# A graph layer on one core: edge tiles of 127 edges in place of 128

**Trace summary.** One profiled execution on the slowest core, in us unless ns is written; L12 is line 12 of the kernel. 1 busy time (PEld: TensorE's weight loads), 2 busy tenths in 40 slices (PEclk: granted clock), 3 DMA queues, 4 the chain that ended last, 5 costly groups with the idle time before them and its releaser, 6 DMA issues.

```text
span 2115.6 us, 33329 instructions
## 1 busy us (share of the span) xinstructions
PE 1705.8 (81%) x7409; PEld 1466.4 (69%) x7409; DVE 1240.9 (59%) x3737; ACT 367.5 (17%) x617; POOL 1579.9 (75%) x1681
## 2 busy tenths in 40 slices
PE   1499999988888878888888888888887878888886
PEld 0378787866677766777767776666776667766676
DVE  6666666655555565555555555555555555555553
ACT  6322222111111111111111111111111111111110
POOL 7777777777777777777777777777777777777774
PEclk9999999988888878888888888888888888888887
DMA  8622222222222222222222222222222222222221
GB/s 221 193 60 61 61 59 63 59 60 60 60 61 58 58 58 61 60 58 59 60 60 60 59 59 60 60 60 60 58 60 60 60 60 59 58 60 61 60 60 35
DMA packets 100575, 140.45 MB, mean 66 GB/s; under 512 B 37327, under 2 KB 72425, under 8 KB 99024
## 3 DMA queue, kind: packets, MB, share of 16 engines
q0 software_dynamic: 53216, 109.04, 20.1%
q1 hardware_dynamic: 47344, 31.25, 5.0%
HBM read 126.54 MB, written 13.68 MB: 66 GB/s over the span
## 4 chain that ended last, share of the span: by engine, by line
POOL 39%; PE 26%; issue 20%; DMA 7%; DVE 4%; DVEq 3%; ACT 1%; POOLq 0%; ACTq 0%
POOL G L418 36%; PE mix L807 13%; PE prod L829 13%; DMA G<-h_table,idx 7%; POOL X_early L397 3%; DVE agg L678 2%; DVE onehot L656 2%; DVEq L668 1%; ACT idx L545 1%; DVEq L678 0%; DVEq L676 0%; POOLq L424 0%; ACTq L545 0%; DMA src_i<-in_src_dram 0%; DVEq L656 0%
## 5 line engine op out<-in xcount | busy, mean ns | idle before, releaser
L418 POOL DMA_INDIRECT G<-h_table,idx x1598 | 1513.0, 947 | 488.8 <-issue 457.8
L829 PE MATMUL prod<-onehot,G 128*128 128x208 f32 x3322 | 1074.8, 413 | 343.7 <-DVE agg L678 170.4
L678 DVE TENSOR_TENSOR agg<-prod,agg 128x208 f32 x1661 | 620.1, 373 | 821.8 <-PE prod L829 755.4
L829 PEld LDWEIGHTS prod<-onehot,G 128*128 128x128 f32 x3322 | 598.3, 224 | 575.8 <-DVE onehot L656 389.3
L807 PEld LDWEIGHTS mix<-W,agg 128*128 128x128 f32 x3552 | 878.7, 312 | 5.4
L807 PE MATMUL mix<-W,agg 128*128 128x128 f32 x3552 | 874.0, 376 | 0.0
L656 DVE TENSOR_SCALAR onehot<-keys_iota,key_t 128x208 f32<-128x208 f32 x1661 | 697.1, 420 | 0.2
L545 ACT ACTIVATE idx<-src_t 128x8 int32 (+1 forms) x220 | 45.7, 208 | 1275.0 <-PE prod L829 1274.9
L527 ACT ACTIVATE agg<-zeros 128x2256 f32<-128x2256 f32 x109 | 226.2, 2075 | 0.0
L522 ACT ACTIVATE out_sb<-mix 128x128 f32<-128x128 f32 x111 | 30.8, 278 | 415.4 <-PE mix L807 415.4
L397 POOL DMA_INDIRECT X_early<-in_x_dram,src_t x63 | 61.6, 977 | 22.3 <-issue 18.9
(11 more groups left out here) (72 smaller groups left out, 99.7 us busy)
## 6 DMA issues: line engine op xcount, KB each, us to landing
G<-h_table,idx POOLq DMA_INDIRECT x1598, 2.5
x_t<-in_x_dram SPq DMA_DIRECT2D x110, 64.0 KB, 1.8
out_dram<-out_sb SPq DMA_DIRECT2D x110, 64.0 KB
xh<-in_x_dram SPq DMA_DIRECT2D x5, 1024.0 KB, 10.8
h_table<-xh SPq DMA_DIRECT2D x5, 1024.0 KB
xh<-in_x_dram SPq DMA_DIRECT2D x1, 1088.0 KB, 20.2
h_table<-xh SPq DMA_DIRECT2D x1, 1088.0 KB
X_early<-in_x_dram,src_t POOLq DMA_INDIRECT x63, 5.8
```

The costliest lines, as they stand in the source:

```text
L418: pool.indirect_dma_start(G[:, j, :], None, h_dram[:, :], bass.IndirectOffsetOnAxis(ap=idx[:, j:j + 1], axis=0)).then_inc(gathered[j], 16)
L678: dve.tensor_tensor(w, prod[j % AHEAD][:, 0:KEYS], w, ALU.add).then_inc(prod_free, 1)
L829: pe.matmul(prod[j % AHEAD][:, 0:KEYS], G[:, j, :], onehot[:, j % AHEAD, :], start=True, stop=True).then_inc(prod_ready, 1)
```

**Starting point.**

- measured time: 2114.43 us, median of 2 runs (2113.08 to 2115.77)
- profiled execution: span 2115.6 us
- TensorE matmul busy: 1705.8 us (81%)
- GpSimd busy: 1579.9 us (75%)
- VectorE busy: 1240.9 us (59%)
- ScalarE busy: 367.5 us (17%)
- mean granted TensorE clock: 0.861 of full speed
- gathers from the table: 1598, at 947 ns each

**Task.**

```python
h = jnp.maximum(_layernorm(x, axis=-1), 0.0)      # x: 12500 x 128
W = jnp.einsum('rb,bio->rio', w_comp, weight)     # 16 relations, 128 x 128 each
h = jnp.einsum('ni,rio->rno', h, W)
msg = h[edge_type_16, src]                        # 212500 edges, sorted by dst
node_repr = jax.ops.segment_sum(msg, dst, num_segments=12500) + h_bias
return x + node_repr
```

**Patch.** A tile holds EP = 127 edges, one to a partition, and the 128th partition is left out of the gather, the one-hot matrix and the contraction. There are 1674 tiles in place of 1661, in 14 blocks in place of 13, and 112 groups in place of 111: 111 full ones, an odd number, and a last one of 9 tiles in place of 11. The two buffers of the group loops therefore end on the other parity. The output buffer now lies in the space of the weights that were loaded at the start.

```diff
     P = 128
+    EP = 127
...
-    TILES = -(-E // P)
+    TILES = -(-E // EP)
...
-        src_i = sb("src_i", [P, BLOCKS, P], I32)
+        src_i = sb("src_i", [P, BLOCKS, EP], I32)
...
-        wt = sb("wt", [Q * B, D, DQ])
+        w_space = sb("w_space", [P, D, DQ])
+        wt = w_space[0:Q * B, :, :]
+        out_sb = w_space[:, 0:2 * D // DQ, :].rearrange("p (t a) b -> p t (a b)", t=2)
...
-                pool.indirect_dma_start(X_early[:, e, :], None, x[:, :],
-                                        bass.IndirectOffsetOnAxis(ap=src_t[:, t:t + 1], axis=0)
+                pool.indirect_dma_start(X_early[0:EP, e, :], None, x[:, :],
+                                        bass.IndirectOffsetOnAxis(ap=src_t[0:EP, t:t + 1], axis=0)
...
-                    pool.indirect_dma_start(G[:, j, :], None, h_dram[:, :],
-                                            bass.IndirectOffsetOnAxis(ap=idx[:, j:j + 1], axis=0)
+                    pool.indirect_dma_start(G[0:EP, j, :], None, h_dram[:, :],
+                                            bass.IndirectOffsetOnAxis(ap=idx[0:EP, j:j + 1], axis=0)
                                             ).then_inc(gathered[j], 16)
...
-                dve.tensor_scalar(onehot[:, slot, :], keys_iota[:, :, 0:R], key_t[:, bass.ds(t, 1)], None,
+                dve.tensor_scalar(onehot[0:EP, slot, :], keys_iota[0:EP, :, 0:R], key_t[0:EP, bass.ds(t, 1)], None,
                                   ALU.is_equal).then_inc(onehot_ready, 1)
...
-                    pe.matmul(prod[j % AHEAD][:, 0:KEYS], G[:, j, :], onehot[:, j % AHEAD, :],
+                    pe.matmul(prod[j % AHEAD][:, 0:KEYS], G[0:EP, j, :], onehot[0:EP, j % AHEAD, :],
                               start=True, stop=True).then_inc(prod_ready, 1)
...
-            products(FULL - 1, TG, False, mix_full(FULL - 2, 0))
+            products(FULL - 2, TG, False, mix_full(FULL - 3, 0))
+            products(FULL - 1, TG, False, mix_full(FULL - 2, 1))
```

More of the change, by code:

```diff
@@ L47, in gnn_kernel @@
     EARLY_CH = 9
-    assert FULL % 2 == 0 and EARLY_GROUPS % 2 == 1 and EARLY % EARLY_CH == 0
-    RUNS = ((1, EARLY_GROUPS - 1, True), (EARLY_GROUPS, FULL - 1 - EARLY_GROUPS, False))
+    assert FULL % 2 == 1 and EARLY_GROUPS % 2 == 1 and EARLY % EARLY_CH == 0
+    RUNS = ((1, EARLY_GROUPS - 1, True), (EARLY_GROUPS, FULL - 2 - EARLY_GROUPS, False))
     MIX_FROM = 2
@@ L74, in gnn_kernel @@
     STAT_ROWS = ROWS + 1 + EARLY
-    FB = (BLOCKS - 1) * P * P
-    TAIL_T = (E - FB) // P
-    TAIL_E = E - FB - TAIL_T * P
+    FB = (BLOCKS - 1) * P * EP
+    TAIL_T = (E - FB) // EP
+    TAIL_E = E - FB - TAIL_T * EP
     h_dram = nc.dram_tensor("h_table", (N, D), F32).ap()
@@ L100, in gnn_kernel @@
         eps_c = sb("eps_c", [P, 1])
-        src_i = sb("src_i", [P, BLOCKS, P], I32)
[L103 to L107, removed]
+        src_i = sb("src_i", [P, BLOCKS, EP], I32)
+        dst_i = sb("dst_i", [P, BLOCKS, EP], I32)
+        nxt_i = sb("nxt_i", [P, BLOCKS, EP], I32)
+        typ_i = sb("typ_i", [P, BLOCKS, EP], I32)
+        rel = sb("rel", [P, BLOCKS, EP])
+        key = sb("key", [P, BLOCKS, EP])
         src_t = sb("src_t", [P, BLOCKS * P + TG], I32)
@@ L136, in gnn_kernel @@
         x_last = sb("x_last", [P, D])
-        out_sb = sb("out_sb", [P, 2, D])
         excess = sb("excess", [P, 5])
@@ L247, in edge_loads @@
             eng.dma_start(tile[:, block:BLOCKS - 1, :],
-                          a[block * P * P:FB].rearrange("(b p e) -> p b e", p=P, e=P)).then_inc(done, 16)
+                          a[block * P * EP:FB].rearrange("(b p e) -> p b e", p=P, e=EP)).then_inc(done, 16)
             eng.dma_start(tile[0:TAIL_T, BLOCKS - 1, :],
-                          a[FB:FB + TAIL_T * P].rearrange("(p e) -> p e", e=P)).then_inc(done, 16)
+                          a[FB:FB + TAIL_T * EP].rearrange("(p e) -> p e", e=EP)).then_inc(done, 16)
             eng.dma_start(tile[TAIL_T:TAIL_T + 1, BLOCKS - 1, 0:TAIL_E - skip],
-                          a[FB + TAIL_T * P:E - skip].rearrange("(p e) -> p e", p=1)).then_inc(done, 16)
+                          a[FB + TAIL_T * EP:E - skip].rearrange("(p e) -> p e", p=1)).then_inc(done, 16)
         def x_chunk(c):
@@ L268, in norm_chunk @@
                 a = ROWS + 1 + k * EARLY_CH
-                return P, a, a + EARLY_CH, lambda r: X_early[:, r - ROWS - 1, :], early_in[k], 16 * EARLY_CH
+                return EP, a, a + EARLY_CH, lambda r: X_early[0:EP, r - ROWS - 1, :], early_in[k], 16 * EARLY_CH
             if c == TABLE_CH - 1:
@@ L289, in general_tiles @@
             with eng.Fori(0, TILES - 1) as t:
-                tile(t, P)
+                tile(t, EP)
             tile(TILES - 1, TAIL_E)
@@ L294, in _ @@
         def _(sp):
-            sp.dma_start(src_i[:, 0:4, :], src[0:4 * P * P].rearrange("(b p e) -> p b e", p=P, e=P)
+            sp.dma_start(src_i[:, 0:4, :], src[0:4 * P * EP].rearrange("(b p e) -> p b e", p=P, e=EP)
                          ).then_inc(src_first_in, 16)
@@ L301, in _ @@
             edge_loads(sp, etype, typ_i, typ_in)
-            sp.dma_start(first_i[0:FULL, 0:TG], dst[0:FULL * TG * P].rearrange(
-                "(g i e) -> g i e", i=TG, e=P)[:, :, 0], allow_slow_non_contiguous=True).then_inc(first_in, 16)
-            sp.dma_start(first_i[0:FULL, TG:TG + 1], dst[TG * P:TG * P * FULL + 1:TG * P].rearrange(
+            sp.dma_start(first_i[0:FULL, 0:TG], dst[0:FULL * TG * EP].rearrange(
+                "(g i e) -> g i e", i=TG, e=EP)[:, :, 0], allow_slow_non_contiguous=True).then_inc(first_in, 16)
+            sp.dma_start(first_i[0:FULL, TG:TG + 1], dst[TG * EP:TG * EP * FULL + 1:TG * EP].rearrange(
                 "(g i) -> g i", i=1), allow_slow_non_contiguous=True).then_inc(first_in, 16)
-            sp.dma_start(first_i[FULL:GROUPS, 0:LAST_TILES], dst[FULL * TG * P:E:P].rearrange(
+            sp.dma_start(first_i[FULL:GROUPS, 0:LAST_TILES], dst[FULL * TG * EP:E:EP].rearrange(
                 "(g i) -> g i", g=1), allow_slow_non_contiguous=True).then_inc(first_in, 16)
-            sp.dma_start(last_i[:, :], dst[FULL * TG * P:FULL * TG * P + 1].partition_broadcast(P)
+            sp.dma_start(last_i[:, :], dst[FULL * TG * EP:FULL * TG * EP + 1].partition_broadcast(P)
                           ).then_inc(last_in, 16)
@@ L335, in _, with rows_of @@
             sp.wait_ge(rows_in, 32)
-            with sp.Fori(0, FULL // 2) as gg:
-                for par in range(2):
-                    g = gg * 2 + par
+            def rows_of(g, par):
                     base = sp.value_load(base_row[0:1, bass.ds(g, 1)], min_val=0, max_val=N - P)
@@ L347, in _ @@
                     sp.sem_inc(out_free, 1)
+            with sp.Fori(0, FULL // 2) as gg:
+                for par in range(2):
+                    rows_of(gg * 2 + par, par)
+            rows_of(FULL - 1, 0)
             with general_path(sp):
@@ L360, in tile @@
                 def tile(t, n):
-                    edges = bass.ds(t * P, n)
+                    edges = bass.ds(t * EP, n)
                     for col, a in ((dst_col, dst), (src_col, src), (typ_col, etype)):
@@ L430, in _ @@
             pool.indirect_dma_start(out[:, :], bass.IndirectOffsetOnAxis(ap=last_idx[:, 0:1], axis=0),
-                                    out_sb[:, 0, :], None, bounds_check=N - 1,
+                                    out_sb[:, 1, :], None, bounds_check=N - 1,
                                     oob_is_err=False).then_inc(last_stored, 16)
@@ L469, in _ @@
                 act.wait_ge(turned, k + 1)
-                act.activation(src_t[:, bs[0] * P:(bs[-1] + 1) * P], turn[k % 2][:, 0:len(bs) * P],
+                act.activation(src_t[0:EP, bs[0] * P:(bs[-1] + 1) * P], turn[k % 2][0:EP, 0:len(bs) * P],
                                ACT.Copy).then_inc(unturned, 1)
@@ L474, in _ @@
             for half, (a, b) in enumerate(((0, IDX_A), (IDX_A, TG))):
-                act.activation(idx[:, a:b], src_t[:, a:b], ACT.Copy
+                act.activation(idx[0:EP, a:b], src_t[0:EP, a:b], ACT.Copy
                                ).then_inc(idx_ready[half], 1)
@@ L482, in _ @@
                 act.wait_ge(turned, len(batches()) + k + 1)
-                act.activation(key_t[:, bs[0] * P:(bs[-1] + 1) * P],
-                               turn[(k + len(batches())) % 2][:, 0:len(bs) * P], ACT.Copy).then_inc(unturned, 1)
+                act.activation(key_t[0:EP, bs[0] * P:(bs[-1] + 1) * P],
+                               turn[(k + len(batches())) % 2][0:EP, 0:len(bs) * P], ACT.Copy).then_inc(unturned, 1)
             def place_w(k):
@@ L536, in step @@
                         col = bass.ds(e + (ROWS + 1), 1)
-                        last = act.activation(G[:, TABLE_TILES + i, :],
-                                              X_early[:, bass.ds(e, 1), :].rearrange("p e d -> p (e d)"),
-                                              ACT.Relu, bias=shift[:, col], scale=rstd[:, col])
```

(29 more changed lines are left out.)

**Estimate beforehand.** GpSimd's gathers were taken to bound nearly the whole run: 1611 x 1.10 = 1772 us, plus about 40 us at TensorE's floor, plus 114 us outside the gathers, gave 1926 us; predicted 1930 us, range 1790 to 2160.

**After the run.** Run time went up by 130.1%.

The changed kernel takes 4867.05 us (median of 2 runs, 4866.09 to 4868.0) against 2114.43 us: a ratio of 2.3007, 95% interval 2.2965 to 2.3049. The profiled execution's span is 4864.3 us.

The account below looks back on a forecast made before the run.

Parts of the forecast that it names:

- What bounds the kernel: GpSimd's gathers bound nearly the whole run: one issues every 1.25 us, and all 1598 take 1971 us.
- The price of the added tiles: Gather loop: 1611 gathers, 13 more, at an unchanged 1.25 us each add 16 us, giving 2131 us.
- All rows of a gather on one queue: Gathers' queues: 127 is prime and can't be cut into equal shares, so each gather goes to one engine's queue.
- one queue in place of sixteen taken as less work for GpSimd: GpSimd's gathers: one run of entries written in place of sixteen, estimated to save 0.15 us a gather, so 1.10 us.
- The strongest way to slower: GpSimd writes 127 entries for one queue one by one, 1.40 us a gather, 2369 us; slower by over 2% given 0.27.
- The longer transfer: Gathered rows: landing goes from 2.5 to about 6.3 us; a buffer returns after seven gathers, 7.7 us, so nearly fits.
- TensorE's floor: Groups of twelve gathers, at the cheaper price, meet TensorE's floor of some 15 us, adding about 40 us.

**Why the prediction was wrong.**

The main cause: a gather of 127 rows costs GpSimd 2.55 us in place of 0.95, and GpSimd's gathers, one after the other, bound the run. With 127-row gathers alone, and tiles, groups and buffers as before (the 128th edge of each tile left out of the sums), the kernel took 4823.46 us; with the gathers of the changed kernel put back to 128 rows, and all else of the change kept, it took 2129.87.

- **What bounds the kernel: right.** The prediction took the gathers' 1.25 us from start to start as the beat of the run. After the change the beat is 2.85 us, and 1611 x 2.854 = 4598 us of the 4864.3 us span lie in that loop.
- **The price of the added tiles: right.** It counted 13 more gathers, 16 us, 2131 us at an unchanged price. With 128-row gathers the changed tiling took 2129.87 us, 0.6% over the kernel before (interval 0.42 to 0.75%).
- **All rows of a gather on one queue: borne out.** The prediction expected a gather of 127 rows, a prime number, to go to one DMA engine's queue. By the sizes of the packets on the gathers' queue a gather has a single run of 127 rows: fifteen packets of 8 and one of 7. The Trainium skill, "DMA: Bandwidth & Descriptors", section "Why a DMA increments its semaphore by 16 and not by 1", has the number of engines as the largest up to 16 that divides the slowest dimension of both access patterns, and so 127 partitions on one engine; the trace agrees, with 1674 packets of 7 rows in 1674 gathers, and fourteen runs of 9 where 126 rows were gathered.
- **The step that failed: one queue in place of sixteen taken as less work for GpSimd.** The prediction had it write one run of entries where it wrote sixteen, and put the saving at 0.15 us, 1.10 us a gather from start to start; no row stood behind that size. It measured 2.85 us from start to start. The other fifteen queues aren't left out: beside the 127 rows, a gather moved 240 small packets, by their sizes fifteen runs of 127 entries of 4 bytes. GpSimd's time went by the rows of one share, that is, of the run that one queue gets. In a kernel with fifteen row counts it was 0.85 us plus 13.5 ns for each row of one share, to within 0.05 us: 8 rows a share (128) 0.95 us, 25 (125) 1.21, 31 (124) 1.30, 127 (127) 2.56. Two readings fit these times and packets alike, and no run parts them: GpSimd writes one entry to all sixteen queues at each step, 8 steps for 128 rows and 127 for 127, or it pays about 0.84 ns (13.5 / 16) for each entry of every queue, 128 entries against 2032.
- **The strongest way to slower: nearly the right mechanism, mis-sized.** The prediction's rival was 127 entries written one by one, at 1.40 us a gather from start to start and 2369 us in all. The time did go by the length of the one run, but the term measured 2.85 us. The rows of the kernel before held the 0.95 us of eight rows a share and nothing that split it into a fixed part and a part by the row, so the 1.40 was a guess, and the top of the range, 2160 us, lay below even that rival's time.
- **The longer transfer: nearly sized, and without effect.** The time from a gather's issue to its landing was put at 6.3 us and was 7.9 us (2.5 before). With gathers 2.85 us apart, seven of them give 20 us, and GpSimd waited 2.4 us in all for indices.
- **TensorE's floor: never met.** The prediction added about 40 us where cheaper gathers would run into TensorE. They became dearer, TensorE waited 2026.2 us for gathered rows, and no run tries that floor.
- **Left out:** the 63 gathers ahead of the loop became dearer too, 100 us, and pauses among them came to 56 us more. Seven long pauses, after the seventh gather and then after every ninth, make nearly all of it, and each ended 0.60 us after the gather right before it had landed; with 127-row gathers alone they came at the same places. The kernel has no wait there, the profile names none, and what makes them stays open.

**What to carry to other kernels.**

Choose the row count of an indirect gather by its divisors: here the engine's time went by the rows over the largest number up to 16 that divides them, so a gather of 112 rows (944 ns) or 120 (980 ns) cost about what one of 128 did (954 ns), and the primes 127 and 113 took 2.6 and 2.4 us. Most of a cheap gather's price is fixed (16 rows still took 856 ns), so among the counts that divide well the largest is the best. Where an engine bounds the run, a small change in the shape of its instruction is priced by one of that shape, before tiling is built on it; if the trace holds none, the range has to reach as far as the mechanism that is feared could go.

**What was not expected of the hardware.**

- A gather of fewer rows can move many more packets: 272 for 127 rows against 32 for 128, with 4-byte entries on the queues that carry no data.
- One VectorE instruction was held up by GpSimd's longer gathers. The copy of 16 numbers a partition between windows took 177 ns before and 1131 ns after; with the changed tiling and 128-row gathers it took 189 ns. VectorE's other large groups kept their times: the one-hot matrices 420 ns in both kernels, the sums 373 and 375. The copies of the changed kernel, those with 128 rows put back, and one copy of the changed kernel beside the gather that it ran into:

```profile
L695 DVE COPY agg<-agg 128x16 f32 x111 | 125.6, 1131 | 0.0
```

```profile
L696 DVE COPY agg<-agg 128x16 f32 x111 | 20.9, 189 | 0.0
```

```profile
2425.65 2.55 POOL L423 DMA_INDIRECT G<-h_table,idx  x1 [0.30 <-issue]
...
2427.11 1.09 DVE L695 COPY agg<-agg 128x16 f32 x1
```

  This gather and this copy both end at 2428.20 us. In the changed kernel 100 of the 111 copies took over 0.3 us, and each of them ended within 0.02 us of the end of a gather. The eleven others began 0.20 to 0.54 us after a gather's start and took 0.16 to 0.17 us. The Trainium skill, "SBUF — State Buffer", section "Who interferes with whom", has VectorE in its two-port modes and GpSimd contend for a shared pair of ports that the first to issue holds for its whole instruction. The 100 copies that ended with a gather agree with that; the eleven that ran through inside one don't, so here the ports, if they are the cause, weren't held for a gather's first half microsecond. That it is the ports is argued, not shown. It cost nothing that shows: the chain that ended last has no VectorE time in it.
- TensorE's granted clock fell in the slow kernel. Before the change, the stretch from 1000 to 2000 us shows TensorE busy for 821.74 us at a granted clock of 0.85. After it, by stretches:

```profile
300.00:400.00 100.00, 63.75 (x195) 51.71 (x193) 34.73 (x93) 11.78 (x21) 89.33 (x36) 0.98 0.18 30
400.00:460.00 60.00, 39.67 (x119) 31.85 (x118) 18.76 (x55) 7.86 (x14) 53.59 (x22) 0.50 0.17 29
1000.00:2000.00 1000.00, 538.10 (x1532) 403.62 (x1532) 278.56 (x730) 63.75 (x95) 893.25 (x351) 0.50 0.18 29
```

  The first pair of numbers is the stretch, the next TensorE's busy time, and the third from the end its granted clock. From 300 to 400 us TensorE was busy for 63.75 us at 0.98; in the two stretches below it was granted 0.50, that is 1.2 GHz, and 0.54 to 0.59 in those between them. With the changed tiling and 128-row gathers it was busy 832.24 us from 1000 to 2000 us, at 0.83. So the lower clock goes with the dearer gathers, for which TensorE waits. The matmuls of the products went from a mean of 413 ns to 613, and TensorE still made 1% of the chain.
